# Differential attention with a written plan of jobs: the jobs from the transposes of o on stand one unit sooner

## The chip, the cores and the metric

One core of one Trainium2 chip. The metric is the device time of the whole program in microseconds, lower is better. Three runs of the kernel before took 1512.31, 1513.86 and 1516.53 us (median 1513.86).

## What is computed

The program is two layers on x of 4 batches x 512 tokens x 256: differential attention, a mixture of experts with top-1 routing, a cross-attention with 16 heads of 64, and a quantised feed-forward network with a convolution. Only the first part is touched:

```python
q = (query @ W_q).reshape(b, s, H, 2 * DH)...   # H = 16 heads, DH = 16, query = layernorm(x)
k = (key @ W_k)...                              # key = value = ctx_1024
v = (value @ W_v).reshape(b, s, H, DH)...
s1 = q1 @ k1^T * SCALE + attn_mask              # per head 512 x 512
s2 = q2 @ k2^T * SCALE + attn_mask
attn = softmax(s1) - lam * softmax(s2)          # lam per head
out = attn @ v
out = out / rms(out) * rms_scale * 0.2
x = x + out @ W_o
```

## The kernel before, in words

The first stage (`diff_attention`, to line 687) works in **units**. A unit is one head and one tile of 128 query rows: 16 heads x 4 tiles = 64 units in each of 4 batches, u = 0 to 63 in a batch. Every engine has its own `body(b, u, ...)` and runs through the same units; semaphores alone tie them. What a unit u holds on each engine, for different heads by fixed lags:

- PE (lines 383 to 402): two score matmuls of unit u into two of four PSUM banks (`scores`, L350), which wait until DVE has read those banks two units before; in units with u % 4 = 0 the values product of a head, eight matmuls (`values`, L370, lag 16); four transposes of a tile column of attn (`turn`, L359, lag 11); in units with u % 8 = 6 the small products that turn the values (`turn_out`, L377); then the planned jobs.
- ScalarE (lines 471 to 482): copy of the transposed tile (L464), copy of a planned job's product (`copy_product`, L421 to L433), two exponentials (L456) that wait for DVE's masks, and in units with u % 8 = 3 the copy of the values (L469).
- DVE (lines 636 to 678): `ready` (waits for the scores of the unit; for the mask and, at u % 4 = 1, for the exponentials of the head before), `combine` (L596, prob1 + coef * prob2, both in SBUF), at u % 4 = 1 a reciprocal of 8 elements (L582), `add_mask` for the first map (L578, reads PSUM, writes prob and the row's negated maximum), at u % 4 = 1 the coefficients (L587, 4 elements for each partition, reads row_sum and row_inv in SBUF), `add_mask` for the second map, at u % 8 = 6 the `gather` (L602), and then work of planned jobs: `add_out` (L634), `normalise_x` (L517 to L522), `split` (L530).
- POOL (lines 280 to 290): for each q or k job `third_part`: a cast of `rest` to bf16 (L283) and a subtraction of it from `rest` (L285).
- SyncE (lines 248 to 267): at u % 4 = 3 the load of a mask of 1 MB for the head after next, which waits until DVE is through with unit u; at one unit of a batch the load of the next batch's context; for each q or k job `pack`, six DMAs that spread the three bf16 parts over `k_packed` or `q_packed`.

**The plan** is a list of (unit, kind, index, batch offset), written by hand. `planned(u, ..., delay, half)` returns the jobs of unit u. A "qk" job is a product of two matmuls of 128x512 into one PSUM bank that all jobs share (`job_ps`): PE issues the first half (k = 0) at its unit and the second at the next; ScalarE copies it one unit after the plan's unit (COPY_JOB 0, plus half 1), DVE splits it two units after (SPLIT_JOB 1), POOL takes its third part three units after and SyncE packs it four units after (WRITE_JOB 3). A product on PE waits until the job before has left the bank (`released`). The other kinds have no halves. Batch 0 has its own plan (FIRST_PLAN), which ends with the entries of PLAN whose batch offset is 1. The jobs "turn_o" (two products that transpose the normalised output, L322) and "out" (product with W_o, L328) finish the batch before; "in" (four transposes each of the next context and normalised x, L304), then "qk" 0 to 5 prepare the next one. q and k jobs 6 and 7 and the two "v" jobs of a batch run in its own units 1 to 15.

```python
if u == NEXT_XN - 1 and not last:
    if not first:
        sp.wait_ge(S["wo_mm"], b * 2)
    load_ctx(b + 1)
```

Of the kernel before, what the change touches and what calls it, by code (L numbers as in the profile page):

```python
# [73 lines left out]
def diff_attention(nc, ctx_outer, T, A):  # L74
# [6 lines left out]
    with ExitStack() as ctx:  # L81
# [3 lines left out]
        def sem(name):  # L85
# [60 lines left out]
        BLOCKS = HEADS // 2  # L146

        COEF, COMBINE, TURN, COPY, VALUES, COPY_VALUES, TURN_OUT, GATHER = 5, 6, 11, 11, 16, 15, 18, 18
        OUT_SQUARES, OUT_ROOT, OUT_NORM, NEXT_XN = 14, 15, 16, 28

        PLAN = [(1, "qk", 6, 0), (5, "qk", 7, 0), (12, "v", 0, 0), (14, "v", 1, 0),
                (21, "turn_o", 0, -1), (23, "turn_o", 1, -1), (25, "out", 0, -1), (28, "out", 1, -1),
                (31, "in", 0, 1), (33, "in", 1, 1), (35, "in", 2, 1), (37, "in", 3, 1), (39, "qk", 0, 1), (43, "qk", 1, 1),
                (47, "qk", 2, 1), (51, "qk", 3, 1), (55, "qk", 4, 1), (59, "qk", 5, 1)]

        START = [("in", 0), ("in", 1), ("in", 2), ("in", 3), ("qk", 0), ("qk", 1)]
        FIRST_PLAN = [(1, "qk", 2, 0), (5, "qk", 3, 0), (8, "qk", 4, 0), (12, "v", 0, 0), (14, "v", 1, 0),
# [1978 lines left out]
def program(nc, A, out):  # L2138
    with ExitStack() as ctx:
# [15 lines left out]
        with nc.Block() as block:  # L2155
            @block.gpsimd
            def _(pool):
# [4 lines left out]
                pool.affine_select(out=T["ident"][:, :], in_=T["ident"][:, :], compare_op=ALU.not_equal, fill=1.0, base=0,  # L2162
                                   pattern=[[-1, P]], channel_multiplier=1).then_inc(T["ident_ready"], 1)
        diff_attention(nc, ctx, T, A)
        T["wkv"] = ctx.enter_context(nc.sbuf_tensor("wkv", [P, DK, 2 * INNER], F32))
        T["kT"] = ctx.enter_context(nc.sbuf_tensor("kT", [P, PAIRS, SEQ], F32))
# [25 lines left out]
```

## Time and profile before

| | |
|---|---|
| median of three runs | 1513.86 us (1512.31 to 1516.53) |
| the profiled execution, its own time | 1508.65 us |
| its span, first to last instruction | 1506.9 us |
| mean granted clock of PE | 0.932 of full speed |
| first stage in the span | about 31.9 to 596 us |

The page gives each engine's busy time over the span; the timeline gives instructions in order with start and duration, and in brackets the idle time of the engine ahead of one and what ended it. A unit lasts about 2.2 us in the first stage: 564 us for 256 units.

### The profile page before, as it was taken

How to read it: one execution, taken by the hardware profiler on the slowest of the kernel's cores; microseconds unless marked ns; L12 is line 12 of the kernel's file. 1: busy time of each engine (PE TensorE's matmuls, PEld its weight loads, DVE VectorE, ACT ScalarE, POOL GpSimd, SP SyncE). 2: the span in 40 equal slices, each digit the busy share in tenths (PEclk: the TensorE clock that was granted, in tenths of full speed). 3: DMA queues.
4: the chain of work that ended last, by engine and by line, in shares of the span. 5: the costliest groups of instructions: out<-in, count | busy, mean ns of one | idle time of the engine just before them, and what ended most of it. 6: DMA issues, size and time to landing. Idle time of an engine off the chain costs nothing. (4 is left out here: it accounts for less than half of the span.)

```text
span 1506.9 us, 19754 instructions
## 1 busy us (share of the span) xinstructions
PE 1268.1 (84%) x6068; PEld 695.8 (46%) x6082; DVE 1092.9 (73%) x2494; ACT 867.2 (58%) x1876; POOL 346.1 (23%) x234
## 2 busy tenths in 40 slices
PE   4888988888888887598999848999999999999943
PEld 2444444444444444466999822345225522542331
DVE  5999999998999999541222257745886588667887
ACT  3989999998999999232121106532563256325521
POOL 2212200220021000021000056800770176027400
PEclk8989989998999999779999979999999999999976
DMA  7668843783377232475555350110011001100100
GB/s 223 200 204 232 210 133 133 188 223 113 127 196 222 104 122 84 135 251 180 200 172 179 136 185 1 29 29 14 1 29 29 28 0 28 28 14 1 29 0 28
DMA packets 105728, 167.37 MB, mean 111 GB/s; under 512 B 8872, under 2 KB 63224, under 8 KB 104368
## 3 DMA queue, kind: packets, MB, share of 16 engines
q1 hardware_dynamic: 100352, 158.67, 34.6%
q0 software_dynamic: 1984, 4.72, 1.0%
q10 hardware_dynamic: 3312, 3.02, 0.6%
q8 instruction: 37, 0.61, 0.2%
q14 instruction: 43, 0.35, 0.1%
HBM read 130.74 MB, written 10.47 MB: 94 GB/s over the span
## 5 line engine op out<-in xcount | busy, mean ns | idle before, releaser
L456 ACT ACTIVATE a_prob<-a_prob,a_neg_max 128x512 f32<-128x512 f32 x512 | 369.2, 731 | 18.9 <-DVE a_neg_max L578 18.3
L578 DVE CUSTOM_DVE_ANT_0 a_prob<-a_bank,a_mask 128x512 f32<-128x512 f32 x512 | 331.9, 675 | 1.3 <-PE a_bank L350 1.3
L350 PE MATMUL a_bank<-a_k_packed,a_q_packed 96*128 96x512 bf16 x512 | 188.5, 403 | 85.7 <-DVE a_neg_max L578 70.6
L596 DVE SCALAR_TENSOR_TENSOR a_attn<-a_prob,a_coef 128x512 f32<-128x512 f32 x256 | 198.2, 775 | 14.2 <-PE a_bank L350 10.4
L1733 ACT ACTIVATE c_prob<-c_prob 128x1024 f32<-128x1024 f32 x128 | 134.9, 1056 | 120.5 <-DVE c_prob L1859 119.9
L1859 DVE TENSOR_SCALAR c_prob<-c_scores 128x1024 f32<-128x1024 f32 x128 | 153.4, 1211 | 53.5 <-PE c_scores L1436 52.0
L359 PE MATMUL a_bank<-ident,a_attn 128*128 128x128 f32 x1024 | 166.3, 287 | 7.9 <-ACT a_attnT L464 7.5
L359 PEld LDWEIGHTS a_bank<-ident,a_attn 128*128 128x128 f32 x1024 | 125.2, 146 | 98.2 <-issue 55.9
L1383 POOL TENSOR_TENSOR c_key_sum<-c_key_sum,c_prob 128x1024 f32<-128x1024 f32 x64 | 151.9, 2374 | 8.8 <-POOL c_key_sum L1383 4.1
L464 ACT COPY a_attnT<-a_bank 128x512 f32<-128x512 f32 x256 | 149.4, 585 | 6.8 <-PE a_bank L359 6.6
L1436 PE MATMUL c_scores<-c_qT,kT 64*128 64x512 f32 x512 | 135.6, 639 | 18.8 <-DVE c_prob L1859 13.5
L350 PEld LDWEIGHTS a_bank<-a_k_packed,a_q_packed 96*128 96x128 bf16 x512 | 52.1, 102 | 201.0 <-DVE a_neg_max L578 164.7
L1383 POOL TENSOR_TENSOR c_key_sum<-c_prob 128x1024 f32<-128x1024 f32 x32 | 75.8, 2367 | 223.7 <-ACT c_prob L1733 223.7
L283 POOL CAST a_part<-a_rest 128x512 bf16<-128x512 f32 x30 | 31.5, 1049 | 402.5 <-DVE a_rest L530 402.5
L1447 PE MATMUL c_values<-c_prob,v 128*64 128x512 f32 x512 | 123.2, 605 | 0.0
L456 ACT ACTIVATION_READ_ACCUMULATOR a_prob<-a_prob,a_neg_max 128x1 f32 x512 | 105.1, 205 | 0.0
L1023 ACT ACTIVATE b_hiddenT<-b_bank,b_b_t 128x128 f32<-128x128 f32 x92 | 26.2, 368 | 135.7 <-PE b_bank L949 135.7
L1436 PEld LDWEIGHTS c_scores<-c_qT,kT 64*128 64x128 f32 x512 | 43.5, 188 | 105.8 <-DVE c_prob L1859 59.9
L949 PE MATMUL b_bank<-b_x_slotsT,b_w 128*128 128x128 f32 x736 | 86.6, 280 | 1.4 <-ACT b_x_slotsT L1013 1.4
L949 PEld LDWEIGHTS b_bank<-b_x_slotsT,b_w 128*128 128x128 f32 x736 | 86.4, 196 | 2.3 <-issue 1.7
L1139 DVE TENSOR_SCALAR b_hiddenT<-b_bank,b_b_t 128x128 f32<-128x128 f32 x92 | 25.9, 344 | 81.1 <-PE b_bank L949 81.1
L958 PE MATMUL b_bank<-b_w_all,b_hiddenT 128*128 x368 | 81.5, 379 | 1.8 <-ACT b_hiddenT L1023 1.8
(287 smaller groups left out, 1824.0 us busy)
## 6 DMA issues: line engine op xcount, KB each, us to landing
a_mask<-in_mask_Bx16xSxS_ff_dram SPq DMA_DIRECT2D x64, 1024.0 KB, 5.5
b_w<-in_L_ffn_W_dram SPq DMA_DIRECT2D x24, 1024.0 KB, 4.8
a_k_packed<-a_part SPq DMA_DIRECT2D x96, 128.0 KB, 5.4
a_q_packed<-a_part SPq DMA_DIRECT2D x96, 128.0 KB, 5.4
b_w_all<-in_L_ffn_W_dram SPq DMA_DIRECT2D x8, 1024.0 KB, 12.1
c_recip_b<-c_recip_d SPq DMA_DIRECT2D x14, 512.0 KB, 5.6
x_sorted<-zeros SPq DMA_DIRECT2D x24, 128.0 KB, 5.6
b_x_slots<-x_sorted SPq DMA_DIRECT2D x24, 128.0 KB, 2.8
```

Of the source, the lines that this page charges most:

```text
L350: pe.matmul(score_ps[n % 4][:, :], q_packed[:, hm, q * P:(q + 1) * P], k_packed[:, hm, :], start=True, stop=True).then_inc(S["scores"], 1)
L359: mm = pe.transpose(turn_ps[w % 2][:, q * P:(q + 1) * P], attn[:, h % 2, q, k * P:(k + 1) * P], ident[:, :])
L456: act.activation(tile, tile, ACT.Exp, bias=neg_max[:, h % 2, q, m:m + 1], scale=-1.0, accum_out=row_sum[:, h % 2, m, q:q + 1]).then_inc(S[ ...
L464: act.copy(attnT[:, place(h, k), :], turn_ps[w % 2][:, :]).then_inc(S["attnT_ready"], 1)
L578: dve.tensor_tensor_reduce(prob[:, h % 2, q, m, :], score_ps[(u * MAPS + m) % 4][:, :], mask[:, h % 2, q, :], -1.0, 3.0e38, ALU.add, ALU.m ...
L596: dve.scalar_tensor_tensor(out=attn[:, h % 2, q, :], in0=prob[:, h % 2, q, 1, :], scalar=coef[:, h % 2, q:q + 1], in1=prob[:, h % 2, q, 0, ...
L949: mm = pe.matmul(psum[2 + 2 * r + f // 4][:, (f % 4) * P:(f % 4 + 1) * P], w1[:, r, k * FF + f * P:k * FF + (f + 1) * P], x_slotsT[:, r, k ...
L1383: s = pool.tensor_tensor(acc, begin, prob[:, p % 2, k, :, :], ALU.add)
L1436: mm = pe.matmul(score_ps[:, 2 * (k % 2) + m, :], kT[part, p, k * P:(k + 1) * P], qT[part, p, :], start=True, stop=True)
L1447: mm = pe.matmul(value_ps[m * HD:(m + 1) * HD, g % 2, :], v[:, k, (2 * g + m) * HD:(2 * g + m + 1) * HD], prob[:, g % 2, k, m, :], start=k ...
L1733: act.activation(tile, tile, ACT.Exp).then_inc(S["exp"], 1)
L1859: dve.tensor_scalar(prob[:, p % 2, k, :, :], score_ps[:, 2 * (k % 2):2 * (k % 2) + 2, :], -CLIP, CLIP, ALU.max, ALU.min).then_inc(S["clipp ...
```

## The change

All entries of PLAN from unit 21 on stand one unit sooner, and so does NEXT_XN, the unit in which DVE normalises the next batch's x (SyncE's load of the context stands a unit ahead of it). FIRST_PLAN takes over the moved entries of the next batch; its own entries, and those of units 1 to 14, stay.

```diff
-        OUT_SQUARES, OUT_ROOT, OUT_NORM, NEXT_XN = 14, 15, 16, 28
+        OUT_SQUARES, OUT_ROOT, OUT_NORM, NEXT_XN = 14, 15, 16, 27
 
         PLAN = [(1, "qk", 6, 0), (5, "qk", 7, 0), (12, "v", 0, 0), (14, "v", 1, 0),
-                (21, "turn_o", 0, -1), (23, "turn_o", 1, -1), (25, "out", 0, -1), (28, "out", 1, -1),
-                (31, "in", 0, 1), (33, "in", 1, 1), (35, "in", 2, 1), (37, "in", 3, 1), (39, "qk", 0, 1), (43, "qk", 1, 1),
-                (47, "qk", 2, 1), (51, "qk", 3, 1), (55, "qk", 4, 1), (59, "qk", 5, 1)]
+                (20, "turn_o", 0, -1), (22, "turn_o", 1, -1), (24, "out", 0, -1), (27, "out", 1, -1),
+                (30, "in", 0, 1), (32, "in", 1, 1), (34, "in", 2, 1), (36, "in", 3, 1), (38, "qk", 0, 1), (42, "qk", 1, 1),
+                (46, "qk", 2, 1), (50, "qk", 3, 1), (54, "qk", 4, 1), (58, "qk", 5, 1)]
```

With the new entries the second halves of the q and k products stand at units 39, 43, ... 59, the units with values at 40, 44, ... 60.

## Rows read from the trace of the kernel before

**Rows 1.** The page, busy time of each engine over the span.

```profile
PE 1268.1 (84%) x6068; PEld 695.8 (46%) x6082; DVE 1092.9 (73%) x2494; ACT 867.2 (58%) x1876; POOL 346.1 (23%) x234
```

**Rows 2.** Windows: stretch, its length, then each engine's busy us, clock, DMA.

```profile
31.90:596.00 564.10, 474.54 (x2529) 248.74 (x2528) 546.73 (x1497) 535.50 (x1361) 66.21 (x60) 0.94 0.57 168
...
264.70:315.00 50.30, 43.38 (x226) 20.48 (x225) 50.30 (x138) 49.20 (x127) 13.33 (x12) 0.97 0.73 193
```

**Rows 3.** Waits of DVE, 31.9 to 596 us: total, times, longest.

```profile
DVE a_attn L596 <- PE a_bank L350: 10.4, 10, 2.8
DVE a_attn L596 <- ACT a_prob L456: 3.3, 7, 0.7
```

**Rows 4.** Waits of DVE, 264 to 315 us (second batch, units 41 to 63).

```profile
DVE a_attn L596 <- ACT a_prob L456: 0.5, 1, 0.5
```

**Rows 5.** Timeline of DVE: start, us; split and combines, units 41 to 43.

```profile
266.05 0.69 DVE L530 SCALAR_TENSOR_TENSOR a_rest<-a_bank,a_part 128x512 f32<-128x512 f32 x1
266.65 0.74 DVE L596 SCALAR_TENSOR_TENSOR a_attn<-a_prob,a_coef 128x512 f32<-128x512 f32 x1
...
268.53 1.12 DVE L596 SCALAR_TENSOR_TENSOR a_attn<-a_prob,a_coef 128x512 f32<-128x512 f32 x1
```

**Rows 6.** Timeline of POOL, the same stretch: cast and subtraction.

```profile
266.80 1.06 POOL L283 CAST a_part<-a_rest 128x512 bf16<-128x512 f32 x1 [76.13 <-DVE a_rest L530]
267.94 1.16 POOL L285 TENSOR_TENSOR a_part<-a_rest,a_part 128x512 bf16<-128x512 f32 x1
```

**Rows 7.** Timeline of POOL, first batch, unit 4 (no combine on DVE yet).

```profile
38.73 0.61 POOL L283 CAST a_part<-a_rest 128x512 bf16<-128x512 f32 x1 [30.03 <-DVE a_rest L530]
```

**Rows 8.** Timeline of DVE, combine behind the gather of unit 46.

```profile
277.45 0.91 DVE L596 SCALAR_TENSOR_TENSOR a_attn<-a_prob,a_coef 128x512 f32<-128x512 f32 x1
```

**Rows 9.** Timeline of DVE, unit 45 (u % 4 = 1): combine and coefficients.

```profile
272.68 0.74 DVE L596 SCALAR_TENSOR_TENSOR a_attn<-a_prob,a_coef 128x512 f32<-128x512 f32 x1
...
274.02 0.21 DVE L587 SCALAR_TENSOR_TENSOR a_coef<-a_row_sum,a_neg_lam,a_row_inv 128x4 f32<-128x4 f32 x1
```

**Rows 10.** Timelines of POOL and DVE, first batch, unit 28.

```profile
90.67 1.16 POOL L285 TENSOR_TENSOR a_part<-a_rest,a_part 128x512 bf16<-128x512 f32 x1
...
91.26 0.59 DVE L517 COPY a_norm_now<-moments 128x8 f32<-128x8 f32 x1
```

**Rows 11.** Third stage: timelines of POOL and DVE; line L1787, ns min/median/max.

```profile
928.00 2.35 POOL L1383 TENSOR_TENSOR c_key_sum<-c_key_sum,c_prob 128x1024 f32<-128x1024 f32 x1
...
928.06 2.44 DVE L1787 TENSOR_SCALAR rows<-rows,c_now 128x256 f32<-128x256 f32 x1
...
1073.44 2.35 POOL L1383 TENSOR_TENSOR c_key_sum<-c_key_sum,c_prob 128x1024 f32<-128x1024 f32 x1 [0.16 <-POOL c_key_sum L1383]
...
1073.42 2.52 DVE L1787 TENSOR_SCALAR rows<-rows,c_now 128x256 f32<-128x256 f32 x1
...
L1787 DVE TENSOR_SCALAR rows<-rows,c_now x12: 399/401/2518, 928.1 to 1225.0; 128x256 f32<-128x256 f32 x12
```

**Rows 12.** Timeline of PE: values, transposes of o, output product.

```profile
217.15 1.94 PE L370 MATMUL a_bank<-a_attnT,a_v 128*32 128x512 f32 x8
...
220.79 0.60 PE L322 MATMUL a_bank<-ident,a_o_norm 128*128 128x128 f32 x4
221.23 0.60 PE L350 MATMUL a_bank<-a_k_packed,a_q_packed 96*128 96x512 bf16 x2
...
268.99 1.06 PE L370 MATMUL a_bank<-a_attnT,a_v 128*32 128x512 f32 x8
...
372.60 1.99 PE L328 MATMUL a_bank<-a_wo,a_oT 128*128 128x256 f32 x8
374.43 0.60 PE L350 MATMUL a_bank<-a_k_packed,a_q_packed 96*128 96x512 bf16 x2
```

**Rows 13.** Timeline of PE, first batch, unit 31: wait for the next context.

```profile
98.31 1.09 PE L304 MATMUL a_bank<-ident,a_oT 128*128 128x128 f32 x4 [1.37 <-DMA a_oT<-in_ctx_dram]
```

**Rows 14.** The page, DMA issues: KB each, median us to landing.

```profile
a_mask<-in_mask_Bx16xSxS_ff_dram SPq DMA_DIRECT2D x64, 1024.0 KB, 5.5
```

## The prediction

> The kernel works in three stages, and the change touches only the first, so only that one is read. A measurement of this kernel tells a change from none from about 0.3% on, some 4.5 us.
>
> **What bounds the stage.** First the page: TensorE (PE) is busiest over the whole span [rows 1], but that is a mean over stages. The windows view cuts out the first stage, 31.9 to 596 us: VectorE (DVE) is busy 546.7 of 564.1 us, ScalarE 535.5, PE 474.5. In the stretch in which the q and k jobs of the next batch run (units 41 to 63 of the second batch), DVE is busy 50.3 of 50.3 us [rows 2]. So DVE is the bound there, with ScalarE just behind. The list of waits then tells what DVE lacks: 10.4 us in ten waits for scores from PE, 3.3 us in seven for exponentials [rows 3]. The same list for the stretch of the q and k jobs holds one wait of 0.5 us, for ScalarE, at the start of unit 41; the first and third batch show the same single wait [rows 4]. **No wait for PE stands where the halves of q and k products meet the units with values.** Taking them out of those units frees PE, which nobody waits for: worth nothing. Its cover is DVE's own full queue.
>
> **What moves.** The next batch's q and k jobs stand at 38, 42, ... 58 instead of 39, ... 59. Everything hung on them moves with them: PE's halves, ScalarE's copy, DVE's split (from units 41, 45, ... 61 to 40, 44, ... 60), GpSimd's (POOL's) two steps one unit later, SyncE's six DMAs after that. Six jobs in each of three batches: 18.
>
> **The price on DVE.** In the old place the order is split, combine, POOL's pair beside it. POOL's cast starts at 266.80 while the combine of 266.65 runs, and takes 1.06 us [rows 5, 6]; in the one job with no combine beside it it takes 0.61 [rows 7]. The subtraction on POOL starts at 267.94 and ends at 269.10 [rows 6]. The two masks, which read PSUM, run beside it at full speed, but the combine at 268.53 takes 1.12 instead of 0.74 to 0.75 and ends 0.55 behind the subtraction [rows 5]. In units with a gather ahead of the combine, it takes 0.91 [rows 8]. So today a job costs DVE 0.37 us or 0.17 us in turn, 3 of each, 1.62 us in a batch. A combine reads two SBUF operands; it and the POOL instruction hold each other off.
>
> In the new place the unit behind the split is one with u % 4 = 1. There DVE also runs a reciprocal and the coefficients (L587), a tiny instruction with two SBUF operands. Clock both from the combine's start. POOL's subtraction starts 267.94 - 266.65 = 1.29 us behind it and ends 2.45 behind it [rows 5, 6]. The coefficients start 274.02 - 272.68 = 1.34 us behind it, between the two masks in the order of the code [rows 9]. They come 0.05 us after the subtraction. Does an instruction so small wait, and who wins so close a race?
> - Size: the copy of 8 elements at 91.26 (L517) meets the subtraction of 90.67, and takes 0.59 us; it ends 0.02 us behind that subtraction [rows 10]. A small instruction waits in full.
> - The race: in the third stage a DVE instruction that starts 0.06 us behind a POOL addition takes 2.44 us, and one that starts 0.02 us ahead of it 2.52, where the median of the line is 0.40 [rows 11]. POOL wins a near tie.
>
> The Trainium skill, "SBUF — State Buffer", section "SBUF: two separate sides", says that DVE and GpSimd share a port pair under an exclusive lock: a DVE instruction with two SBUF inputs and a GpSimd one that reads SBUF exclude each other, whichever starts first keeps the pair to its end, and size plays no part. By that rule the coefficients are held, as I take below; the DVE instruction that started 0.02 us earlier and still waited shows that the start in the profile is not exactly the moment of the lock [rows 11].
>
> So I take the coefficients as held to the subtraction's end: they end at 2.45 + 0.02 = 2.47 (as the copy) to 2.52, instead of 1.34 + 0.21 = 1.55. That is 0.92 to 0.97 us; I take 0.93. The second mask, queued behind them, starts that much later, and ScalarE's second exponential and PE's next use of that bank wait with it. The next combine then starts long after 2.45 and is free. The bounds of the price are 0 (the coefficients get the port) and 1.0. I take the upper side because the nearest rows in time distance (0.06 and -0.02 against 0.05) both show a full wait.
>
> The first job of a batch differs: DVE waits 0.5 us for ScalarE at the start of unit 41 [rows 4]. That wait now falls between split and combine. ScalarE's copy has moved ahead of the exponentials waited for, but the split (0.69 [rows 5]) has moved ahead of the wait too, so it stays about 0.5. POOL's cast runs free in 0.61, its subtraction comes early and is itself held by the combine, and the coefficients meet only its end: an estimate of 0.3 us against the 0.37 of today.
>
> Sum for a batch: five jobs x 0.93 = 4.65, less their old 3 x 0.17 + 2 x 0.37 = 1.25, is +3.4; the first job -0.1; together +3.3. Three batches: **+10.0 us**.
>
> **The other moves.** The first transpose of o moves from unit 21 to 20, a unit with values. It costs PE 221.23 - 220.79 = 0.44 us in its queue [rows 12]. In the second batch PE is at the lower of its two clocks there (the eight value matmuls take 1.94 us against 1.06 [rows 12]) and DVE already waits; the wait grows by some 0.5, and a wait of 0.3 for ScalarE four units on shrinks by as much as it is worth. In the others it hardly shows. The first output product moves to unit 24, beside values; it costs 374.43 - 372.60 = 1.83 us of PE [rows 12], and ends where a ScalarE wait ends today, 0.2 late at worst. I take +0.5 for all. The second output product leaves the unit with values and normalise_x moves with it: nothing, since PE works through it while DVE is busy with normalise_x. The load of the next context is queued one unit sooner, and is used one unit sooner: PE's wait for it, 1.37 us in the first batch [rows 13], stays about as it is; between -1 and +1 over all batches, taken as 0. On SyncE the six DMAs of a pack now leave ahead of a mask load instead of behind it. A mask lands in 5.5 us [rows 14] and is wanted five units (some 11 us) after its issue; if that cover went, DVE would wait at units with u % 4 = 0. The last batch has no q and k jobs of a next one. The tail keeps its order.
>
> Sum: +10.0 + 0.5 = **+10.5 us**. The profiled execution took 1508.65 us (span 1506.9 and 1.75 around it), giving 1519.2; it lies 5.2 us below the median of the runs, 1513.86, so against the median 1524.4.
>
> **Rivals.**
> - A: not slower. The coefficients are not held: they get the port ahead of the subtraction. The decision is a matter of 0.05 us, and no row has this very pair in this order. Then the subtraction follows and the next combine meets its last 0.36 us, as with a gather: 0.17 for every job. Five jobs: 0.85 instead of 1.25 a batch, first job as well about 0.2 less, three batches -1.8, with the +0.5: 1512.6. For it: the closeness. Against it: rows 11 and 10.
> - B: faster. As A, and the waits for PE that the moved jobs had a part in go too (units 32 and 33 of three batches, and the second batch's unit 21; about half of the 10.4 us [rows 3]). PE would have to keep its upper clock there. 1513.9 - 1.3 - 5 = 1508. Against it: three of the moved jobs now meet values.
> - C: slower still. DVE's stalls leave PE idle, and it falls to the lower clock in the q and k stretch, where value matmuls then take 0.9 us longer [rows 12] and DVE waits for scores. Once a batch at 1 to 2 us: 1524.4 + 5 = 1529. The threshold is PE's slack over DVE. In the present traces it is never used up in that stretch [rows 4].
> - That the change doesn't do what it says is excluded by its numbers: halves at 39, 43, ... miss values at 40, 44, ...
>
> **Chances.** Forecast 0.63, A 0.18, B 0.06, C 0.13. The forecast's own range is 1519 to 1528 (price 0.8 to 1.0, other moves -1 to +2, and the scatter of the median). The range that holds 8 in 10 must take in A: 1512 to 1529. Faster by over 0.3% is B; within it A, and a little of the forecast if stalls lie partly in slack; slower the rest.
>
> **What would show it.** In the changed trace: coefficients (L587) in units 45, 49, ... 61 lasting about 1.1 us instead of 0.21, 15 times; combines of 1.12 and 0.91 gone from that stretch; still one ScalarE wait at unit 41. Wrong if L587 keeps its 0.21 everywhere, or if the stall is there and the stretch isn't longer.

## The result and the profile after

The changed kernel takes 1522.72 us (median of 6 runs, 1522.40 to 1526.61), the kernel before 1512.59 in the same comparison (6 runs). The ratio is 1.0068, 95% interval 1.0054 to 1.0082: slower, by 10.1 us in the medians. The prediction was +10.5.

The windows view, cut at the changed kernel's own first stage, answers to [rows 2] (stretch, length, busy us and number of instructions of PE, weight loads, DVE, ScalarE and POOL, granted clock, DMA share and GB/s):

```profile
32.70:606.20 573.50, 477.05 (x2522) 250.58 (x2520) 556.57 (x1497) 539.20 (x1361) 65.86 (x60) 0.93 0.54 165
```

The stage is 573.5 us long instead of 564.1, and DVE is busy 556.6 instead of 546.7. So 9.4 us were added in the stage that was changed, and they are DVE's busy time (9.9 more); its idle time, length less busy, is 16.9 against 17.4 us. (The two profiled executions differ by 13.8 us; the other 4.4 lie outside the stage, in code that the change doesn't touch, and the medians don't show them.)

Which instructions grew stands in two rows of the groups by line, of DVE alone in the same window (busy us, mean ns | idle before):

```profile
L596 DVE SCALAR_TENSOR_TENSOR a_attn<-a_prob,a_coef 128x512 f32<-128x512 f32 x251 | 190.3, 758 | 12.6 <-PE a_bank L350 9.7 <-ACT a_prob L456 1.8 <-PE a_bank L359 0.8
...
L587 DVE SCALAR_TENSOR_TENSOR a_coef<-a_row_sum,a_neg_lam,a_row_inv 128x4 f32<-128x4 f32 x63 | 27.8, 442 | 0.0
```

The coefficients have gone from a mean of about 0.21 us [rows 9] to 0.44: 0.23 x 64 = 14.5 us more. The 256 combines have gone from a mean of 0.776 to 0.758 us: 4.6 less. Together 9.9 us. The line view of L587 gives minimum, median and maximum, and shows that it is a few long ones, not all:

```profile
L587 DVE SCALAR_TENSOR_TENSOR a_coef<-a_row_sum,a_neg_lam,a_row_inv x64: 205/218/1130, 41.9 to 608.2; 128x4 f32<-128x4 f32 x64
```

The timelines of DVE and POOL in the second batch, unit 45, answer to [rows 5, 6, 9]:

```profile
277.52 1.13 DVE L587 SCALAR_TENSOR_TENSOR a_coef<-a_row_sum,a_neg_lam,a_row_inv 128x4 f32<-128x4 f32 x1
278.57 0.68 DVE L578 CUSTOM_DVE_ANT_0 a_prob<-a_bank,a_mask 128x512 f32<-128x512 f32 x1
...
279.18 0.74 DVE L596 SCALAR_TENSOR_TENSOR a_attn<-a_prob,a_coef 128x512 f32<-128x512 f32 x1
```

```profile
277.47 1.16 POOL L285 TENSOR_TENSOR a_part<-a_rest,a_part 128x512 bf16<-128x512 f32 x1
```

Read it so: the subtraction starts at 277.47, the coefficients 0.05 behind it. It ends at 278.63, they end at 278.65. The mask behind them starts late, and the next combine, at 0.74, is free. All 15 such units look like this. In the first job of each batch the timeline of DVE reads:

```profile
267.48 0.87 DVE L596 SCALAR_TENSOR_TENSOR a_attn<-a_prob,a_coef 128x512 f32<-128x512 f32 x1 [0.35 <-ACT a_prob L456]
...
268.95 0.44 DVE L587 SCALAR_TENSOR_TENSOR a_coef<-a_row_sum,a_neg_lam,a_row_inv 128x4 f32<-128x4 f32 x1
```

The wait for ScalarE is there, 0.35 us, and the coefficients lose only 0.23. The combine loses 0.13: it starts 0.29 us behind POOL's cast (267.19, 0.61 us long), which holds it. From unit 42 to the end of that batch DVE's list of waits is empty. Over the whole stage it answers to [rows 3]:

```profile
DVE a_attn L596 <- PE a_bank L350: 9.7, 12, 2.1
...
DVE a_attn L596 <- ACT a_prob L456: 1.8, 4, 0.7
```

These waits of the combine for PE hardly moved: 9.7 us against 10.4. All of DVE's waits for PE in the stage, those of the masks and for other lines of PE with them, are 12.9 us against 11.7.

### The profile page after: what moved, and what is told of

Read it like the earlier page. It is cut to its first block and busy times, and to the rows that moved or that the text cites. A ratio compares the mean times of both kernels' runs of the same rounds, so it can differ in the third digit from the quotient of the medians.

```text
span 1520.7 us, 19767 instructions
## 1 busy us (share of the span) xinstructions
PE 1276.9 (84%) x6081; PEld 701.2 (46%) x6082; DVE 1101.3 (72%) x2494; ACT 871.6 (57%) x1876; POOL 346.1 (23%) x234
## 5 line engine op out<-in xcount | busy, mean ns | idle before, releaser
L596 DVE SCALAR_TENSOR_TENSOR a_attn<-a_prob,a_coef 128x512 f32<-128x512 f32 x256 | 193.7, 758 | 13.5 <-PE a_bank L350 9.7
L456 ACT ACTIVATION_READ_ACCUMULATOR a_prob<-a_prob,a_neg_max 128x1 f32 x512 | 102.0, 199 | 0.0
## 6 DMA issues: line engine op xcount, KB each, us to landing
b_w_all<-in_L_ffn_W_dram SPq DMA_DIRECT2D x8, 1024.0 KB, 11.7
```

Of the source, the lines that this page charges most:

```text
L456: act.activation(tile, tile, ACT.Exp, bias=neg_max[:, h % 2, q, m:m + 1], scale=-1.0, accum_out=row_sum[:, h % 2, m, q:q + 1]).then_inc(S[ ...
L596: dve.scalar_tensor_tensor(out=attn[:, h % 2, q, :], in0=prob[:, h % 2, q, 1, :], scalar=coef[:, h % 2, q:q + 1], in1=prob[:, h % 2, q, 0, ...
```

## The experiments

All times are medians beside runs of the kernel before on the same chip; ratios are to it, with a 95% interval.

**1. The other moves alone** (the changed plan, q and k jobs back).

```diff
-                (38, "qk", 0, 1), (42, "qk", 1, 1), (46, "qk", 2, 1), (50, "qk", 3, 1), (54, "qk", 4, 1), (58, "qk", 5, 1)]
+                (39, "qk", 0, 1), (43, "qk", 1, 1), (47, "qk", 2, 1), (51, "qk", 3, 1), (55, "qk", 4, 1), (59, "qk", 5, 1)]
```

> The changed kernel with the q and k jobs of the next batch back at 39, 43, ... 59; the transposes of o, the output products, the inputs and normalise_x stay one unit sooner. Theory (the ten microseconds come from the coefficients, which POOL's subtraction holds in the units behind the moved splits): L587 keeps 0.21 us everywhere, time within -2 to +3 us of the kernel before, some 1513. Rival (the cost comes from jobs that now stand beside values): the time stays near 1520.

Measured: 1514.83 against 1512.07 us, ratio 1.0026 (1.0012 to 1.0040). L587 stays at 0.21 us (maximum 0.223). The time lies at the upper end of the theory's band and far from the rival. The trace shows waits that can make the 2.8 us: in units 40 and 41 of each of the three batches DVE now waits for PE, 0.9 us each time. The list of waits of DVE from 257 to 268 us of this kernel:

```profile
DVE a_attn L596 <- PE a_bank L350: 1.8, 2, 0.9
```

PE is at its lower clock there (granted 0.50 of full speed from 260.0 to 262.5 us): 1.91 us for the two matmuls of a half against 1.02 for the two of the next half (timeline of PE; ahead of it stood two waits for ScalarE of 0.41 and 0.57 us):

```profile
260.70 1.91 PE L309 MATMUL a_bank<-a_ctxT,a_wk 128*128 128x512 f32 x2
...
264.73 1.02 PE L309 MATMUL a_bank<-a_ctxT,a_wk 128*128 128x512 f32 x2
```

The fully changed kernel doesn't have these two waits, so this price isn't part of its ten microseconds.

**2. The q and k jobs alone** (the plan before, five of the six jobs moved).

```diff
-                (39, "qk", 0, 1), (43, "qk", 1, 1), (47, "qk", 2, 1), (51, "qk", 3, 1), (55, "qk", 4, 1), (59, "qk", 5, 1)]
+                (39, "qk", 0, 1), (42, "qk", 1, 1), (46, "qk", 2, 1), (50, "qk", 3, 1), (54, "qk", 4, 1), (58, "qk", 5, 1)]
```

> The kernel before with five of the six q and k jobs of the next batch moved (at 42, 46, 50, 54, 58; the first stays at 39), and nothing else. Theory: 15 coefficients of 1.12 us again and 6 + 6 + 3 old stalls of combines gone, which the changed kernel shows too: 3.4 us a batch, 10 in all, plus up to 1 us a batch for PE, which now waits for the first job's split before the second product: 1520 to 1524. Rival (the transposes, outputs and inputs that stand beside values make a part of the ten): below 1518.

Measured: 1523.53 against 1512.11 us, ratio 1.0078 (1.0062 to 1.0095): these five jobs alone cost as much as the whole change, with no transpose, output or input moved. The line view:

```profile
L587 DVE SCALAR_TENSOR_TENSOR a_coef<-a_row_sum,a_neg_lam,a_row_inv x64: 208/218/1133, 41.5 to 609.7; 128x4 f32<-128x4 f32 x64
```

**3. Only PE and ScalarE keep the new places** (splits, third parts and packs of the moved jobs one unit later).

```diff
-            return [... if p[0] + delay + (half if p[1] == "qk" else 0) == u]
+            return [... if p[0] + delay + (half + (delay > 0 and p[3] > 0) if p[1] == "qk" else 0) == u]
```

> The changed kernel with everything moved, but DVE's split, POOL's third part and SyncE's pack of the next batch's q and k jobs one unit later, back in their old units; PE's halves and ScalarE's copies stay in the new ones. Theory: coefficients at 0.21 us, combines at 1.12 and 0.91 again, 1513 us give or take 2, though PE now waits for each split before it begins the next product. Rival (PE's and ScalarE's new places cost the time): stays near 1522.

Measured: 1528.09 against 1512.07 us, ratio 1.0110 (1.0088 to 1.0132). The coefficients were back at 0.21 us as the theory wants, but the time was 15 us above the theory's forecast and 6 above the rival's. The edit brought a cost of its own, which I had set too low: the shared bank is freed a unit later, so PE stands still for the split ahead of each product. Timeline of PE, unit 42 of the second batch:

```profile
270.27 0.66 PE L359 MATMUL a_bank<-ident,a_attn 128*128 128x128 f32 x4 [1.02 <-ACT a_attnT L464]
272.61 1.42 PE L309 MATMUL a_bank<-a_xnT,a_wq 128*128 128x512 f32 x2 [1.68 <-DVE a_rest L530]
```

and DVE's waits over the stage:

```profile
DVE a_attn L596 <- PE a_bank L350: 22.2, 23, 3.2
DVE a_attn L596 <- ACT a_prob L456: 8.2, 9, 1.5
```

These two are 30.4 us, against 13.7 in the kernel before [rows 3]. Its time doesn't tell the theories apart, but DVE's busy time does (windows view of the stage):

```profile
33.20:615.30 582.10, 483.41 (x2529) 257.90 (x2528) 546.76 (x1497) 537.36 (x1361) 66.23 (x60) 0.91 0.57 162
```

DVE is busy 546.8 us, as in the kernel before (546.7): what the changed kernel had added there is gone, and the whole loss is waiting. The bank's release is a second tie between the engines.

**4 and 5. No subtraction on POOL, with either plan.** The third bf16 part of q and k is zero in all jobs but the first two.

```diff
-                    pool.tensor_tensor(part[:, i % 2, 2, :], rest[:, :], part[:, i % 2, 1, :], ALU.subtract).then_inc(S["part3"], 1)
+                    pool.memset(part[:, i % 2, 2, :], 0.0).then_inc(S["part3"], 1)
```

With the changed plan:

> The changed kernel with POOL's subtraction replaced by a memset of the third part to zero, so the third bf16 part of q and k is left out (but for the first two jobs). Theory: nothing holds DVE any more. 15 coefficients x 0.91 + 3 x 0.23 = 14.3 us go, and 11 stalls of combines in other q and k jobs x 0.37 = 4.1 us: 1522.7 - 18.4 = 1504. Rival (the coefficients last long for another cause, or the memset holds them too): 1518 to 1523.

Measured: 1502.65 against 1512.07 us, ratio 0.9933 (0.9914 to 0.9953).

With the plan before:

> The kernel before with POOL's subtraction replaced by a memset, as in the run with the changed plan (the third bf16 part of q and k is left out, but for the first two jobs). Theory: the change costs time through the port alone, so the two plans without the subtraction are equal: 1512.1 less 3 x 1.62 and 11 x 0.37 is 1503, within 3 us of the 1502.7 of the changed plan. Rival (the change also costs by its places beside values): this one is faster than 1502.7 by 3 us or more; or the halves off the values units do help: slower by 3 or more.

Measured: 1502.36 against 1510.39 us, ratio 0.9942 (0.9922 to 0.9961). Without the subtraction the two plans lie 0.3 us apart in the medians; against their own runs of the kernel before they gain 9.4 and 8.0 us, 1.4 apart, and these intervals, some 3 us to each side, overlap. The groups by line of DVE, first of the changed plan, then of the plan before, agree too, and the memset, 0.52 us long in the subtraction's place, holds no coefficients:

```profile
L587 DVE SCALAR_TENSOR_TENSOR a_coef<-a_row_sum,a_neg_lam,a_row_inv 128x4 f32<-128x4 f32 x64 | 13.9, 217 | 0.0
```

```profile
L587 DVE SCALAR_TENSOR_TENSOR a_coef<-a_row_sum,a_neg_lam,a_row_inv 128x4 f32<-128x4 f32 x64 | 14.0, 219 | 0.0
```

So but for its meeting with that one POOL instruction the change neither costs nor gains more than the few microseconds that these runs can't resolve. Halves that miss the units with values are worth no measurable time, as the list of waits without one for PE said.

**6. The order of arrival turned round** (the changed kernel, POOL's subtraction behind the coefficients).

```diff
+                    if coefs is not None:
+                        pool.wait_ge(S["coef_ready"], coefs)
                     pool.tensor_tensor(part[:, i % 2, 2, :], rest[:, :], part[:, i % 2, 1, :], ALU.subtract).then_inc(S["part3"], 1)
```

> The changed kernel; POOL's subtraction waits until the coefficients of the unit are done, for the 18 moved jobs. Theory (order of arrival decides a lock): coefficients at 0.21 us, the subtraction starts some 1.6 us behind the combine, and the next combine starts 2.1 behind it and is held about 0.5 us: 15 x (0.91 - 0.5) = 6 us less, 1516.5. Rival (the two only slow each other down while both run, or the coefficients wait for something else): no less than 1521.

Measured: 1518.76 against 1512.07 us, ratio 1.0046 (1.0030 to 1.0062), half way between the two forecasts (1516.5, and 1521 or more). Timeline of DVE (in this kernel lines from 285 on stand two further), then of POOL:

```profile
278.08 0.21 DVE L589 SCALAR_TENSOR_TENSOR a_coef<-a_row_sum,a_neg_lam,a_row_inv 128x4 f32<-128x4 f32 x1
...
278.83 1.32 DVE L598 SCALAR_TENSOR_TENSOR a_attn<-a_prob,a_coef 128x512 f32<-128x512 f32 x1
```

```profile
278.44 1.16 POOL L287 TENSOR_TENSOR a_part<-a_rest,a_part 128x512 bf16<-128x512 f32 x1 [0.49 <-DVE a_coef L589]
```

Same two instructions, same operands: the coefficients are short as soon as they come first, and the stall (1.32 - 0.74 = 0.58 us instead of 0.92) moves to the combine, which comes second. The theory had 0.5 for it and forgot the first jobs: in these three the combine now loses 0.58 us too, where the coefficients had lost 0.23. Both together, 15 x 0.34 - 3 x 0.35 = 4.05 us less than in the changed kernel, come to 1522.7 - 4.05 = 1518.7 us, the time that was measured.

**7. Coefficients behind the second mask** (the changed kernel, the two calls exchanged).

```diff
-                    if sums:
-                        coefficients(sums[0])
                     if not tail:
                         add_mask(u, 1)
+                    if sums:
+                        coefficients(sums[0])
```

> The changed kernel with the coefficients issued behind the second mask instead of between the two. Theory: they then come 0.6 us later and are held some 0.3 us instead of 0.9, and the combine is free: 15 x 0.6 = 9 us less than 1522.7; but each of the 64 combines that need new coefficients now waits for them directly, 0 to 0.1 us each: 1514 to 1520. Rival (their length is not due to the subtraction's end): they keep about 1.1 us, 1522 or more.

Measured: 1533.58 against 1510.39 us, ratio 1.0144 (1.0119 to 1.0169). In the units of the jobs the coefficients last 0.52 us (maximum 0.528), as the theory says. But the combine that follows waits for them directly. The list of waits of DVE over the stage:

```profile
DVE a_attn L596 <- DVE a_coef L587: 7.5, 37, 0.2
```

That is 0.2 us a time; 21 more waits of 0.20 us at the same place are put down to PE. From mask to mask such a unit grew from 1.97 to 2.26 us, 64 times in the stage: 0.29 x 64 = 18.6, where I had allowed 6. The mask between a result and its reader had covered that.

**8. The split ahead of the second mask**, in the kernel before and in the changed one.

```diff
+                    for kind, i, o in [] if tail else planned(u, first, last, SPLIT_JOB):
+                        if kind == "qk":
+                            split(i, b + o)
                     if sums:
                         coefficients(sums[0])
                     if not tail:
                         add_mask(u, 1)
...
-                        for kind, i, o in planned(u, first, last, SPLIT_JOB):
-                            if kind == "qk":
-                                split(i, b + o)
```

In the kernel before:

> The kernel before with DVE's split ahead of the second mask instead of behind it, same plan. Theory: the cast then runs free in 0.61 us, the combine starts ahead of the subtraction and keeps the port, and the subtraction ends before the combine after next: no combine at 1.12 or 0.91 any more. 4.9 us in the moved jobs' places and 4.1 in the others less: 1503 to 1506. Rival (ScalarE, whose second exponential now starts 0.6 us later in those units, takes it back): 1510 to 1514.

Measured: **1502.13 against 1510.39 us, ratio 0.9939 (0.9920 to 0.9958)**, the version that beats both, with the output complete. It is 0.9 us below the forecast; the gain is 8.3 us against the 9.0 forecast. DVE, unit 45 of the second batch, then POOL:

```profile
271.29 0.74 DVE L596 SCALAR_TENSOR_TENSOR a_attn<-a_prob,a_coef 128x512 f32<-128x512 f32 x1
...
273.38 0.74 DVE L596 SCALAR_TENSOR_TENSOR a_attn<-a_prob,a_coef 128x512 f32<-128x512 f32 x1
```

```profile
270.70 0.61 POOL L283 CAST a_part<-a_rest 128x512 bf16<-128x512 f32 x1 [5.97 <-DVE a_rest L530]
271.39 1.67 POOL L285 TENSOR_TENSOR a_part<-a_rest,a_part 128x512 bf16<-128x512 f32 x1
```

Now the combine starts 0.10 us ahead of the subtraction and keeps the port; it is POOL that waits (1.67 instead of 1.16), and POOL has time. The subtraction ends at 273.06, before the next combine. No combine of the stage lasts over 0.76 us any more, and the time is that without any subtraction (1502.4).

In the changed kernel:

> The changed kernel with DVE's split ahead of the second mask. Theory: the combine holds the subtraction until it is done, the subtraction ends some 2.3 us behind the split, and the coefficients start 1.9 behind it: held for about 0.25 us instead of 0.9, with the rest of the stalls gone: 1507 to 1511. Rival: as for the same edit in the kernel before, 1516 or more.

Measured: 1509.12 against 1510.39 us, ratio 0.9989 (0.9976 to 1.0002). The time is within the forecast, and the coefficients of 15 units last 0.44 us instead of 1.13, as forecast. In the first job of each batch the timelines of DVE and POOL show a near tie that the forecast missed:

```profile
263.04 1.75 DVE L596 SCALAR_TENSOR_TENSOR a_attn<-a_prob,a_coef 128x512 f32<-128x512 f32 x1
```

```profile
263.09 1.15 POOL L285 TENSOR_TENSOR a_part<-a_rest,a_part 128x512 bf16<-128x512 f32 x1
```

The combine starts 0.05 us ahead in the profile and still waits for the subtraction's end: 1.01 us lost, three times.

## Why the prediction was right, point by point

- **The gain is nothing: right.** The list of waits had no wait for PE where the halves met values. Experiments 4 and 5 measure the two plans, freed of the subtraction, at 1502.7 and 1502.4 us, which leaves room for 3 us or so either way.
- **The price of the coefficients: right.** Forecast 0.93 us in 15 units, 1.1 us long in all; the profile has 1.12 to 1.13, so 0.91 to 0.92. Experiment 2 gives the loss to these jobs alone, experiment 6 shows that the order of arrival makes it.
- **The stalls given back: right.** No combine of 1.12 or 0.91 us in the moved jobs; 4.6 us less on the line, against 4.9 worked out for all 18 jobs, less 0.1 each in the three first ones. One collision changed sides unforeseen: with normalise_x a unit sooner, the copy of [rows 10] is free (0.17 us at most), and the subtraction of that job holds the next combine instead (1.12 us). That is about even.
- **The first job: its number right, its working only in part.** Forecast 0.3, all of it on the coefficients; measured 0.23 on the coefficients and 0.10 to 0.13 on the combine, which the forecast had as free: POOL's cast holds it. That the sum still fits is luck. The wait for ScalarE stayed, at 0.35 to 0.39 where about 0.5 was forecast.
- **The other moves: missed in its parts, and small.** Forecast +0.5 us. In the second batch the wait of unit 21 grew from 0.32 to 0.83, as forecast, but the wait of 0.3 four units on didn't shrink with it: it is 0.36, and for PE. The wait of the first context product is gone in the first batch (1.37 us [rows 13]), and with it two waits of DVE in units 32 and 33, 2.8 us together, where I had called it even; but in experiments 4 and 6, with the changed plan, a wait of 1.17 and 0.99 us stands in unit 33 of that batch. In the last batch a wait of 1.34 us stands in unit 21 that was not there; PE's granted clock there is 0.51 of full speed, its lower level (1.2 GHz), the four transposes of o take 1.06 us instead of 0.60 [rows 12], and the timeline of PE shows them in the unit with values:

```profile
515.01 1.94 PE L370 MATMUL a_bank<-a_attnT,a_v 128*32 128x512 f32 x8
...
517.79 1.06 PE L322 MATMUL a_bank<-ident,a_o_norm 128*128 128x128 f32 x4
```

  That the move makes this wait is not shown. With the transposes in their old unit it stands there too, at up to 0.80 us (experiments 2, 5 and 8); with them moved it reached 1.44 (experiment 4), and experiment 1, where they are moved as well, has none. The move may lengthen such a wait by the forecast's half microsecond; whether it comes at all differs from batch to batch under either plan. DVE's idle time doesn't give the term either: its largest part, the wait in unit 13 of three batches, which the change doesn't touch, lies anywhere from 0.56 to 2.76 us in these two profiles. So the term's sign isn't settled: alone, these moves measured +2.8 (experiment 1), by waits that the whole change doesn't show. The parts alone (2.8 and 11.4 us) add up to more than the whole (10.1).
- **Rival A (the coefficients get the port) is refuted** by every profile with the subtraction in that place. **Rival B** needed A. **Rival C** (a lower clock in the stretch of q and k jobs) didn't happen there: DVE has no wait for PE. But something of its kind stands right behind the stretch, and the prediction has no term for it: in units 1 and 2 of the third batch DVE waits 0.60 and 0.75 us for PE, in unit 1 of the second 0.48; the kernel before has no wait there. Windows view and timeline of DVE in the changed kernel:

```profile
320.00:324.00 4.00, 4.00 (x19) 2.42 (x12) 3.40 (x11) 3.37 (x9) 0.00 (x0) 0.50 0.76 208
```

```profile
323.10 0.75 DVE L596 SCALAR_TENSOR_TENSOR a_attn<-a_prob,a_coef 128x512 f32<-128x512 f32 x1 [0.60 <-PE a_bank L350]
...
326.03 0.75 DVE L596 SCALAR_TENSOR_TENSOR a_attn<-a_prob,a_coef 128x512 f32<-128x512 f32 x1 [0.75 <-PE a_bank L359]
```

  The granted clock falls behind the last q and k job in both kernels, but in the kernel before it is back at 1.00 after four microseconds (0.57 from 312 to 316), while here it is 0.69 from 316 to 320 and 0.50 from 320 to 324. It is 1.8 us of this execution. Experiments 2 and 6 show such waits too (1.0 and 1.4 us); no trace with the plan before has them. That the held coefficients bring it about is likely but not shown.
- **The rule of the Trainium skill** that I weighed, from "SBUF — State Buffer", section "SBUF: two separate sides" (an exclusive lock, which whichever starts first keeps for the whole instruction), is borne out by the trace in its result: an instruction of 4 elements for each partition waited 0.92 us. "Whichever starts first" holds in experiments 6 and 8 when the starts lie 0.10 us or more apart. For closer ones the measurement decides, and POOL's won (below).

## What to carry to other kernels

When a step is moved in a full queue, look not only at what it leaves and what it joins, but at what it triggers on another engine, and which instruction will run beside that. A price of 0.37 us was known and small in the old place; in the new one a 0.2 us instruction met the start of the same POOL instruction instead of its end, and paid all of it. If two engines exclude each other, let the one with slack be the one that arrives second, and look which instruction comes next: in experiment 6 POOL came second to the coefficients and held the combine behind them. Here a split moved by one instruction gave 8 us, where a unit's shift of the plan cost 10.

## What the runs showed of the hardware

- In these traces near ties over the shared port go to POOL. A DVE instruction that starts 0.02 us [rows 11] or 0.05 us (split ahead of the second mask, changed plan) before POOL's in the profile waits for it to the end; with 0.10 us (the same split, plan before) or 0.15 us (POOL's cast [rows 5, 6]) it keeps the port, and POOL waits. By the starts in the profile the limit lies between 0.05 and 0.10 us; nearer it wasn't tried.
- What the subtraction or POOL's addition held: combines and coefficients (two SBUF operands), a copy of 8 elements [rows 10], a tensor-scalar of 128x256 [rows 11]. POOL's cast held a combine that started 0.29 us behind it (0.87 us instead of 0.74). What ran beside the subtraction at its usual length: masks (one operand in PSUM), the gather, the reciprocal of 8 elements. A memset on POOL in the subtraction's place held nothing: coefficients that start 0.07 us behind it last 0.21 us.
- A result read by the very next DVE instruction through a semaphore cost 0.2 us of waiting (experiment 7); with a mask in between it cost none.
